# Part of an edge convolution's first matmuls placed in the node-product stage, with the root rows and their bias handled otherwise

## The diff under test

The takes of turn 0 are split: chunks 0 to 5 (90 matmuls, with 18 one-hot matrices) are issued in the product stage, each behind a given batch; chunks 6 and 7 remain at the head of the edge stage, and the takes 0 and 1 of turn 1 come ahead of message step 0. The bias becomes a row of the weights, which meets a row of ones in the transposed state; ScalarE copies the root product out, where VectorE added the bias before. The transposed state is held in a ring of three blocks of three tiles, and PSUM is divided anew: two banks for transposes, three for products (one of them a bank of the takes), three for takes.

```diff
@@ -63,10 +63,18 @@
 IT = 16
 N_IT = NE_T // IT
 FROM_POOL = 11
+TAKEN = IT - FROM_POOL
+NB = -(-TAKEN // 2)
 RESULTS_BEFORE = {0: (0, 1), 2: (2,), 4: (3,), 7: (4,)}
 CHUNKS = tuple(range(3 * h, 3 * h + 3) for h in range(7)) + (range(21, 25),)
 NC = len(CHUNKS)
 SLOTS = (0, 3, 6, 9)
+FIRST_SLOTS = 3
+HOT_BEHIND = {1: 0, 3: 1, 5: 2, 6: 3, 8: 4, 10: 5}
+TAKE_BEHIND = {3: 0, 5: 1, 7: 2, 8: 3, 10: 4, 12: 5}
+IN_PRODUCT = len(TAKE_BEHIND)
+BLK_W2 = 3
+XT_BLOCKS = 3
 RING = 13
...
             ring_hot = s1.enter_context(nc.sbuf_tensor("conv_hot", [P, RING, (IT - FROM_POOL) * ET], F16))
             ctx["hot"] = ring_hot
-            ctx["root"] = nc.alloc_sbuf_tensor_at("conv_root", [P, T, F], F32, offset=convs_at + 2 * RING * (IT - FROM_POOL) * ET - 4 * T * F)
+            ctx["scanned"] = s1.enter_context(nc.sbuf_tensor("conv_scanned", [F, 2, GW], F32))
+            ctx["back"] = s1.enter_context(nc.sbuf_tensor("conv_back", [ET, 2, GT * F], F32))
+            behind = convs_at + 2 * RING * (IT - FROM_POOL) * ET + 2 * 4 * GW + 2 * 4 * GT * F
+            ctx["root"] = nc.alloc_sbuf_tensor_at("conv_root", [P, T, F], F32, offset=behind - 4 * T * F)
+            ctx["acc"] = s1.enter_context(nc.psum_tensor("conv_taken", [128, ACCS, BANK], F32))
             head = ConvHead(ctx, s1)
...
-    turns = [range(i, min(i + BLK, T)) for i in range(0, T, BLK)]
+    blk = BLK_W2 if w2 else BLK
+    turns = [range(i, min(i + blk, T)) for i in range(0, T, blk)]
     batches = [range(i, min(i + per, T)) for i in range(0, T, per)]
     with ExitStack() as st:
         def sb(name, shape, dt=F32):
             return st.enter_context(nc.sbuf_tensor(f"{tag}_{name}", shape, dt))
-        wc = first.wc if first else weights.wc if weights else sb("w", [F, m])
-        xt = sb("xt", [F, N]) if w2 else hs["wide"][0:F, :]
+        wc = first.wc if first else weights.wc if weights else sb("w", [F + 1, m])
+        xt = sb("xt", [F + 1, XT_BLOCKS * blk * P]) if w2 else hs["wide"][0:F, :]
...
-        pt = st.enter_context(nc.psum_tensor(f"{tag}_pt", [128, 3, BANK], F32))
-        py = st.enter_context(nc.psum_tensor(f"{tag}_py", [128, 4, BANK], F32))
-        idle = st.enter_context(nc.psum_tensor(f"{tag}_idle", [128, BANK], F32))
-        s_w, s_t, s_c, s_y, s_hi, s_o, s_ch, s_n, s_m, s_a = (
-            sem(f"{tag}_{n}") for n in ("w", "t", "c", "y", "hi", "o", "ch", "n", "m", "a"))
-        s_w = first.s_w if first else weights.s_w if weights else s_w
+        pts, pys = (2, 3) if w2 else (3, 4)
+        pt = st.enter_context(nc.psum_tensor(f"{tag}_pt", [128, pts, BANK], F32))
+        py = st.enter_context(nc.psum_tensor(f"{tag}_py", [128, 2 if w2 else 4, BANK], F32))
+        idle = py[:, 1, :] if w2 else st.enter_context(nc.psum_tensor(f"{tag}_idle", [128, BANK], F32))
...
+        def product_bank(b):
+
+            return c["acc"][:, ACCS - 1, :] if w2 and b % pys == 2 else py[:, b % pys, :]
+
         def of(r, width):
 
-            b = r.start // per
-            return py[0:P, b % 4, 0:len(r) * m].rearrange("p (t f) -> p t f", f=m)[:, :, width]
+            return product_bank(r.start // per)[0:P, 0:len(r) * m].rearrange("p (t f) -> p t f", f=m)[:, :, width]
+
+        def column(t):
+
+            return t % (XT_BLOCKS * blk) * P if w2 else t * P
...
-                        sp.dma_start(b_row[:, :], row_vector(c, bias, P)).then_inc(s_w, 16)
-
+                        sp.dma_start(wc[F:F + 1, F:m], row_vector(c, bias, 1)).then_inc(s_w, 16)
+                    head.load_srcs(sp, 0)
...
                 pe.wait_ge(s_w, n_w)
+                if w2:
+                    pe.wait_ge(s_ones, 2)
                 if graph_norm:
                     stay_warm(pe, idle, c["ident16"], 110)
                 done = NT if graph_norm else 2
@@ -1102,23 +1127,31 @@
                         turn(done)
                         done += 1
                     if graph_norm:
-                        pe.wait_ge(s_n, NT + (r.stop - 1) // BLK + 1)
+                        pe.wait_ge(s_n, NT + (r.stop - 1) // blk + 1)
                     else:
-                        pe.wait_ge(s_c, (r.stop - 1) // BLK + 1)
-                    if b >= 4:
-                        pe.wait_ge(s_o, b - 3)
+                        pe.wait_ge(s_c, (r.stop - 1) // blk + 1)
+                    if b >= pys:
+                        pe.wait_ge(s_root if w2 else s_o, b - pys + 1)
                     for j, t in enumerate(r):
-                        last = pe.matmul(py[0:P, b % 4, j * m:(j + 1) * m], xt[:, t * P:(t + 1) * P], wc[:, :],
+                        last = pe.matmul(product_bank(b)[0:P, j * m:(j + 1) * m], xt[:, column(t):column(t) + P], wc[:, :],
                                          start=True, stop=True)
                     last.then_inc(s_y, 1)
-                stay_warm(pe, idle, c["ident16"], 16)
+                    if w2 and b in TAKE_BEHIND:
+                        h = TAKE_BEHIND[b]
+                        pe.wait_ge(s_o, CHUNKS[h][-1] // per + 1)
+                        head.take(pe, 0, h, y)
+                if not w2:
+                    stay_warm(pe, idle, c["ident16"], 16)
 
             @block.scalar
             def _(act):
                 def copy(i):
                     r = turns[i]
                     act.wait_ge(s_t, i + 1)
-                    act.activation(xt[0:F, r.start * P:r.stop * P], pt[0:F, i % 3, 0:len(r) * P], ACT.Copy).then_inc(s_c, 1)
+                    if i >= XT_BLOCKS:
+                        act.wait_ge(s_y, (turns[i - XT_BLOCKS].stop - 1) // per + 1)
+                    at_col = column(r.start)
+                    act.activation(xt[0:F, at_col:at_col + len(r) * P], pt[0:F, i % pts, 0:len(r) * P], ACT.Copy).then_inc(s_c, 1)
...
                     def park(a, z):
-                        act.wait_ge(s_o, -(-z // per))
+                        act.wait_ge(s_root, -(-z // per))
                         for ps in (slice(0, WHOLE), slice(WHOLE, P)):
                             act.dma_start(c["root_d"][ps, a:z, :], root[ps, a:z, :]).then_inc(head.s_root, 16)
+
+                    def root_of(b):
+                        r = batches[b]
+                        act.wait_ge(s_o, b + 1)
+                        act.activation(root[:, r.start:r.stop, :], of(r, slice(F, m)), ACT.Copy).then_inc(s_root, 1)
 
                     done, left = 0, list(zip(cuts, cuts[1:]))
                     for b, r in enumerate(batches):
                         while done < NT and needed_by(done, b):
                             copy(done)
                             done += 1
-                        if b == 3:
-                            head.scalar(act)
                         act.wait_ge(s_y, b + 1)
                         act.activation(y[:, r.start:r.stop, 0:F], of(r, slice(0, F)), ACT.Copy, scale=YS).then_inc(s_hi, 1)
-                        if b >= 2 and left[0][1] <= batches[b - 2].stop:
+                        if b == 0:
+                            head.offset_srcs(act, 0)
+                        else:
+                            root_of(b - 1)
+                        if b >= 3 and left[0][1] <= batches[b - 3].stop:
                             park(*left.pop(0))
+                    root_of(len(batches) - 1)
                     for a, z in left:
                         park(a, z)
 
             @block.gpsimd
             def _(pool):
-                if head:
-                    head.gpsimd(pool)
+                if w2:
+                    pool.memset(xt[F:F + 1, :], 1.0).then_inc(s_ones, 1)
+                    pool.memset(wc[F:F + 1, 0:F], 0.0).then_inc(s_ones, 1)
+                    if not conv:
+                        pool.wait_ge(s_ones, 2)
+                        head.gpsimd(pool)
                 if conv:
...
-                    if w2 and b == 0:
-                        v.wait_ge(s_w, n_w)
-                    if head and b == 3:
-                        head.vector(v, wf)
                     if w2:
                         v.wait_ge(s_hi, b + 1)
                         v.scalar_tensor_tensor(y[:, r.start:r.stop, F:m], of(r, slice(0, F)), YS, y[:, r.start:r.stop, 0:F],
-                                               ALU.mult, ALU.subtract)
-                        v.tensor_tensor(root[:, r.start:r.stop, :], of(r, slice(F, m)),
-                                        b_row[:, :].unsqueeze(1).to_broadcast([P, len(r), F]), ALU.add).then_inc(s_o, 1)
+                                               ALU.mult, ALU.subtract).then_inc(s_o, 1)
+                        if b in HOT_BEHIND:
+                            head.one_hots(v, 0, HOT_BEHIND[b])
+                        if b == len(batches) - 1:
+                            head.vector(v, wf)
...
+    def slot(self, i, h):
+
+        return (h % FIRST_SLOTS * FIRST_SLOTS) if i == 0 else SLOTS[h % len(SLOTS)]
+
+    def one_hots(self, v, i, h):
+
+        v.wait_ge(self.s_off, i + 1)
+        if i == 0:
+            if h >= FIRST_SLOTS:
```

(140 more changed lines are left out.)

34 lines of the change are left out of this document (12 added, 22 removed).

## The computation

```python
def _egnn_conv(x, src, dst, edge_attr, W_msg, W_edge, W_root, b):
    msg = x[src] @ W_msg + edge_attr @ W_edge
    agg = jax.ops.segment_max(msg, dst, num_segments=x.shape[0])
    agg = jnp.where(jnp.isneginf(agg), 0.0, agg)
    return agg + x @ W_root + b
c1 = leaky_relu(_egnn_conv(X, src, dst, edge_attr, W1_msg, W1_edge, W1_root, b1))
c2 = leaky_relu(_egnn_conv(c1, src, dst, edge_attr, W2_msg, W2_edge, W2_root, b2))
```

## Baseline

| | |
|---|---|
| time, median of 3 | 2045.52 us |
| profiled execution | 2051.39 us |
| its span in the profile | 2049.6 us |
| busy: PE / DVE / ACT / POOL | 1941.1 / 1267.8 / 675.0 / 739.8 us |
| first product stage, products | 245.4 to 258.8 us |
| first edge stage, message step 0 of turn 0 | 273.92 us |
| second product stage, products | 651.4 to 673.1 us |
| second edge stage, message step 0 of turn 0 | 689.13 us |
| gathers of both edge stages (572) | 977 ns each, 0.30 us apart |

### One profiled run, no edit

One profiled execution on the slowest core, in us unless ns is written; L12 is line 12 of the kernel. 1 busy time (PEld: TensorE's weight loads), 2 busy tenths in 40 slices (PEclk: granted clock), 3 DMA queues, 4 the chain that ended last, 5 costly groups with the idle time before them and its releaser, 6 DMA issues. The chain is left out here.

```text
span 2049.6 us, 56710 instructions
## 1 busy us (share of the span) xinstructions
PE 1941.1 (95%) x23524; PEld 1897.8 (93%) x23524; DVE 1267.8 (62%) x3485; ACT 675.0 (33%) x1939; POOL 739.8 (36%) x762
## 2 busy tenths in 40 slices
PE   4589899999997999999989999999999999999998
PEld 3579789999996899999989999999999999999978
DVE  8955578888885788888876444444444444446445
ACT  6843322222322222222224323323333333334234
POOL 2466467777777577777771000000000000000000
PEclk9899999999998999999999999999999999999989
DMA  3047657676666567677760000000000000000001
GB/s 84 1 144 197 176 145 170 171 171 172 171 170 153 148 168 173 171 171 169 174 167 3 2 2 2 2 2 2 2 2 2 2 2 2 2 2 2 2 2 25
DMA packets 157815, 170.32 MB, mean 83 GB/s; under 512 B 40369, under 2 KB 146284, under 8 KB 157557
## 3 DMA queue, kind: packets, MB, share of 16 engines
q1 hardware_dynamic: 105165, 90.68, 16.4%
q0 software_dynamic: 20464, 32.18, 9.8%
q10 hardware_dynamic: 31928, 43.84, 6.1%
HBM read 100.90 MB, written 65.69 MB: 81 GB/s over the span
## 5 line engine op out<-in xcount | busy, mean ns | idle before, releaser
L1422 POOL DMA_INDIRECT conv_rows<-messages,idx_all x572 | 558.9, 977 | 207.4 <-issue 141.1
L1471 PE MATMUL c_taken<-rows,conv_hot 125*128 125x192 f16 x6500 | 572.4, 247 | 0.0
L1471 PEld LDWEIGHTS c_taken<-rows,conv_hot 125*128 125x128 f16 x6500 | 536.8, 98 | 0.5 <-DVE conv_hot L1537 0.2
L1723 PE MATMUL l_ps<-rows,counts 125*128 125x192 f16 x5625 | 466.2, 246 | 2.8 <-DVE rows L1827 2.8
L1723 PEld LDWEIGHTS l_ps<-rows,counts 125*128 125x128 f16 x5625 | 464.0, 98 | 3.4 <-DVE rows L1827 3.4
L1537 DVE TENSOR_SCALAR conv_hot<-head_offset_srcs 125x640 f16<-125x640 f16 x1300 | 375.6, 345 | 94.6 <-PE c_taken L1471 85.0
L1723 PE MATMUL l_ps<-conv_rows,counts 125*128 125x192 f16 x5000 | 414.0, 246 | 0.7 <-DVE conv_rows L1868 0.7
L1723 PEld LDWEIGHTS l_ps<-conv_rows,counts 125*128 125x128 f16 x5000 | 412.6, 98 | 1.0 <-DVE conv_rows L1868 1.0
L1859 DVE SCALAR_TENSOR_TENSOR l_uf<-l_ps,l_cf,l_wide 125x96 f32<-125x96 f32 x400 | 127.0, 317 | 318.1 <-ACT l_wide L1794 318.1
L1547 DVE TENSOR_TENSOR_SCAN c_scanned<-c_mask,c_scanned,c_msg 96x512 f32<-96x512 bf16 x208 | 265.1, 1274 | 38.3 <-PE c_msg L1460 31.3
L1600 ACT ACTIVATE c_back<-c_tr 128x384 f32<-128x384 f32 x208 | 102.1, 491 | 398.5 <-PE c_tr L1497 381.4
(11 more groups left out here) (297 smaller groups left out, 1773.8 us busy)
## 6 DMA issues: line engine op xcount, KB each, us to landing
running_max<-c_back ACTq DMA_DIRECT2D x208, 192.0 KB
c_attr<-attr_halves SPq DMA_DIRECT2D x206, 128.0 KB
c_mask<-segment_mask SPq DMA_DIRECT2D x206, 96.0 KB
conv_rows<-messages,idx_all POOLq DMA_INDIRECT x572
head_srcs<-sources SPq DMA_DIRECT2D x50, 160.0 KB
l0a_raw<-in_ea_t SPq DMA_DIRECT2D x50, 132.8 KB, 2.7
attr_halves<-l0a_hi SPq DMA_DIRECT2D x50, 132.8 KB, 3.0
attr_halves<-l0a_lo SPq DMA_DIRECT2D x50, 132.8 KB, 2.7
```

What stands on the lines that cost most here:

```text
L1422: pool.indirect_dma_start(out=gat[:, i % 2, j, :], out_offset=None, in_=c["y_d"], in_offset=bass.IndirectOffsetOnAxis(ap=idx_all[:, i * IT ...
L1471: return pe.matmul(acc[:, (NB * i + j // 2) % ACCS, j % 2 * (2 * F):(j % 2 + 1) * (2 * F)], hot[:, slot + k, j * ET:(j + 1) * ET], y[:, t, :],
L1723: return pe.matmul(ps[:, bank, at_col:at_col + 2 * F], at[:, k, t * P:t * P + 128], u[hop % 2][:, k, :], start=(k == 0 and at_col == 0), s ...
```

## Forecast, written ahead of the run

The prediction took GpSimd's gathers to set the earliest time of every message step, with TensorE busy throughout. It summed 2045.5 + 3 (first convolution) + 3.5 (second) = 2052 us, range 2045 to 2058.

## Measured

New time over old: 1.0064, so slower.

The changed kernel takes 2057.95 us (median of 9 runs), the kernel before 2045.51 us (median of 10): a ratio of 1.0064, 95% interval 1.005 to 1.0077. That is 0.0064 x 2045.5 = 13 us slower.

What follows compares the result with a forecast made beforehand.

Steps and rivals of the forecast that it cites:

- removing takes from the head of the edge stage: Edge stages, 90 takes out ahead of message step 0: gain nothing to 1.3 us in first convolution, about 2 us in second.
- GpSimd's gathers at one per 1.25 us: Each edge convolution: gathers, 11 to a turn, set the earliest time of every message step; turn 0's takes lie under their latency.
- net +3 us: First convolution: +3.5 us for a longer product stage and later first gather, net +3 after the edge stage's gain.
- the +3.5 us forecast: First product stage: 75 takes of 6.9 us against 3 to 4 us of idle time, plus 13 root copies on ScalarE.
- nothing to 1.3 us: First convolution's edge stage: the gain from taking 90 takes out ahead of message step 0.
- begin near 661.3 us: Second product stage: TensorE waits for GpSimd's memset of the row of ones; products begin near 661.3 instead of 651.4.
- The step that failed: Second product stage: about 17 us with the takes, part at low clock; last product near 678.5, gathers near 683.
- the whole second convolution at +3.5 us: Second convolution: +5.5 us for the later product stage, less 2 us gained in the edge stage.
- the low clock behind the wait: Second product stage: part of its about 17 us runs at the low clock after the idle time; no separate size given.
- The rival on the other side: Takes fit product stages' idle time, about 2 x 4 us less, 2038; faster by over 0.2% had chance 0.10.

## Review

### Why the prediction was right in its direction and too small in its size

The main cause of the 13 us is a wait. The change lets TensorE's first product wait for a memset of a row of ones on GpSimd. In the second convolution GpSimd is still issuing the gathers of the convolution before, and comes to the memset only at 661.03 us. TensorE stood 8.15 us for it. Started on time, this stage fills idle time while the previous convolution's results trickle in; here it was done all at once and late, with 8.98 us of its work under the 1.2 GHz clock where the kernel before had 4.90. With the row of ones written by VectorE instead, and all else of the change kept, the kernel took 2049.8 us, 1.0023 of the time before: 8.4 of 13 us are gone, give or take 4.5. The wait put alone into the kernel before costs 9.0 us (1.0044, interval 1.0031 to 1.0057), so that the wait is a cause is shown. Its share is less sure: with turn 0's takes put back at the head of the edge stage the same swap of engines is worth 3.5 us (1.0033 against 1.0016), give or take 4.8, and in single profiles of the second convolution the wait is worth 3.3 to 5.1 us and the moved takes about 5. The takes that now stand in the product stages are the second cause. The Trainium skill, page "Trainium Architecture — The Big Picture", section "Inside one NeuronCore", says that each engine has its own instruction stream and that engines synchronize only through semaphores; the trace agrees: the memset, in code the first thing that GpSimd does in the stage, ran right behind the gathers queued ahead of it.

Point by point:

- The prediction held that removing takes from the head of the edge stage brings next to nothing. In time this was right. Leaving 80 of them out of the kernel before, with nothing put in their place, made no difference that can be told (ratio 0.9993, interval 0.9972 to 1.0014), where 2 x 7.3 us would have shown. Its reason, that GpSimd's gathers at one per 1.25 us set the time of the first message steps, is borne out by the changed kernel, which stands 4.8 us for gathered rows in the first edge stage and 3.2 in the second (3.0 and none before). In the kernel with 80 takes left out the takes that remained also stood 4.4 and 3.4 us for VectorE's one-hot matrices, which the prediction did not name.
- The first convolution was forecast at a net +3 us. Its product stage grew by 5.4 us (13.4 to 18.8), more than the +3.5 us forecast. It is the takes that do it: with them put back, and the bias row, the ring and ScalarE's root copies kept, the stage took 13.2 us. Against this, the edge stage gave back 3.2 us of the 5.1 us by which its first gather was late, where nothing to 1.3 us was forecast, since the waits of 2.01 and 0.96 us that the kernel before had in turn 1 were gone; by turn 2 it was 1.9 us late. Two errors, of opposite sign: that 1.9 is near 3 is in part luck.
- That products of the second stage would wait for GpSimd and begin near 661.3 us was right (662.28).
- The step that failed is the next one: that this stage would need about 17 us with the takes, which put the last product near 678.5 and the whole second convolution at +3.5 us. The stage took 23.3 us, the last product came at 685.6, the first gather at 691.72 instead of 683, and the stage behind both convolutions began 12.3 us late; 1.9 of these came from the first convolution, so the second lost 10.4 us. The prediction named the low clock behind the wait, but 17 us is hardly more than the first stage's 13.4 us with the 3.5 us counted for the takes, which leaves nothing for it. The 6.3 us too few are, as an estimate from the rows: 1.8 us for the takes, which made the first stage 18.8 us long and not 17; some 2.3 us for the clock (0.50 for 8.98 us of work, against 4.30 us of it in the first stage of the same kernel); and 1.9 us in which TensorE stood for results from VectorE (1.02 us at 668.10, 0.85 at 679.37). In the kernel before with the wait alone the same stage took 19.9 us with no takes in it; in the changed kernel with its takes put back it took 17.9 us.
- Whether the takes and the wait cost more together than apart is not shown. By the ratios the takes' place is worth 0.0031 where the stage starts late (1.0064 against 1.0033) and 0.0007 where it starts on time (1.0023 against 1.0016), but the difference of the two, 0.0024, is less than its uncertainty of 0.0032, and the single profiles give about 5 us for both.
- The rival on the other side, 8 us of TensorE work mostly kept as gain, did not happen.

What stays open: 3.3 us (1.0016, interval 1.0003 to 1.0028) are left with the row of ones written by VectorE and the takes put back, that is with both causes undone. They are not in the first product stage, which took 13.2 us with the takes back when the clock was low for only 2 us of it. In both kernels with the takes put back, with the wait and without it, the head of the first edge stage, from the last product to message step 0, was longer: 17.6 and 17.4 us, against 15.1 in the kernel before. What they keep of the change there is ScalarE's root copies behind the last product and a ring of three slots where turn 0's one-hot matrices had four; and putting the takes back made the last chunk of these matrices wait for one chunk of takes more. These were not tried apart, so a part of the 3.3 us may be of the experiment's own making.

### What to carry to other kernels

Before you let the critical engine wait for a small setup instruction, look in the trace at what stands ahead of it in that engine's own stream; here a wait for an instruction of 0.16 us, queued behind gathers, cost 9 us (6.3 to 11.6) with nothing else changed. Work moved into another stage's idle time is free only while that stage keeps its idle time. And before work is taken off a busy engine, leave it out once and look whether the time follows: TensorE was busy for 15.00 of 15 us from 275 to 290 us in the kernel before, and yet its work was not what set the pace in the first turns.

### What the runs showed of the hardware that was not expected

The clock behind a wait is a cost of its own, and its size depends on how much work falls under it. After the 8.15 us wait the changed kernel had 10 us at a granted clock of 0.50 with TensorE busy for 8.98 of them; the kernel before had as long a stretch at 0.50 in this stage, but was busy for only 4.90 us of it. With the wait alone in the kernel before it was 11.47 us, and the median product matmul of the stage went from 326 to 524 ns. The clock also moved, without any change in the code, in the first product stage (0.50 for 2 us of it in one kernel and 6.7 in another with the same work, 13.2 and 15.2 us long) and in a product stage 1300 us later (273 or 415 ns in the median), which with its surroundings shifts a span by some 6 us; two single profiles can't be subtracted here without looking for that.
